# DLRM tower: examples on partitions in three tiles' interaction, and SyncE fetching 128 table rows

### What does this kernel compute?

```python
e = stack([tbl_f[ids[:, f]] for f in range(26)], axis=1)        # 512 x 26 x 64, f32
x = layer_norm(dense_t @ Wd.T, gd, bd)                          # 512 x 128, the dense token
y = layer_norm(einsum('bnd,ed->bne', e, Ws), gs, bs)            # 512 x 26 x 128
y = layer_norm(einsum('bne,pn->bep', y, Wsi), gsi, bsi)         # 26 features mixed to 32, norm over the 32
T = concatenate([x[:, None, :], swapaxes(y, 1, 2)], axis=1)     # 512 x 33 x 128
Z = einsum('bnd,bmd->bnm', T, T)                                # Gram matrix of each example
out = layer_norm(Z[:, TRIL_I, TRIL_J] @ Wl.T, gl, bl)           # 528 pairs -> 512
z = out * mask                                                  # 512 columns, the first 384 not zero
h = relu(concatenate([z, dense_t], axis=1) @ W_top1 + b_top1)   # 512 + 256 rows
h = relu(h @ W_top2 + b_top2)
y = h @ W_top3
```

### What does the change do?

Three parts. First, in tiles 0 to 2 the interaction is computed with the features as the stationary operand and the pair weights streamed 512 columns at a time, so that the examples lie on partitions; the variance is then an accumulated square on ScalarE, its root and reciprocal are 128x1, ScalarE scales the 384 kept outputs, TensorE transposes them in three blocks and ScalarE copies them out for the first top layer. The sum over squares on VectorE, the ones matmul for the variance, the 128x128 reciprocal and the scaling of the first layer go. The last tile keeps the old way. Second, for tile 2 the last group of the second half (128 rows) isn't gathered by GpSimd: SyncE loads the row numbers from SBUF into 16 registers at a time and issues 128 DMAs of one row each; groups 10 to 12 of tile 2 get slots of their own in `rows`, so that GpSimd doesn't wait before the last chunk of tiles 2 and 3. Third, the hand-written orders of TensorE, ScalarE and VectorE are changed throughout.

```diff
+OWN_TILE = TILES - 2
...
-        rows = sb("rows", [P, GROUPS, 2, D_SP])
+        rows = sb("rows", [P, GROUPS + len(PAIRS[CHUNKS - 1]), 2, D_SP])
+        own_sb = sb("own_sb", [1, 2 * P], I32)
...
+        def slot(t, g):
+
+            return g + len(PAIRS[CHUNKS - 1]) if t == OWN_TILE and g in PAIRS[CHUNKS - 1] else g
...
             sp.dma_start(ids_sb[:, :, :], ids).then_inc(ids_in, 16)
+            sp.dma_start(own_sb[:, :], own_ids).then_inc(own_in, 16)
             sp.dma_start(F[:, :], first).then_inc(first_in, 16)
...
+            sp.wait_ge(own_in, 16)
+            g = GROUPS - 1
+            held = [sp.alloc_register(f"held{i}") for i in range(16)]
+
+            def fetch(t, k, p0, landed):
+
+                sp.load(held, own_sb[0:1, k * P + p0:k * P + p0 + 16])
+                for p in range(p0, p0 + 16):
+                    f = (P * g + p) % N_SP
+                    v = sp.snap(held[p - p0])
+                    sp.dma_start(rows[p:p + 1, slot(t, g), 1, :], table[bass.ds(v + starts[f], 1), :])\
+                        .then_inc(landed, 16)
+
+            for p0 in range(0, P, 16):
+                fetch(OWN_TILE, 0, p0, own_landed)
             sp.wait_ge(out_put, TILES)
...
             for t in range(TILES):
                 for m in range(CHUNKS):
-                    if t:
+                    if t and (m < CHUNKS - 1 or t < OWN_TILE):
 
                         pool.wait_ge(mix_done, n(t - 1, min(m + 1, CHUNKS - 1)))
                     for g in PAIRS[m]:
-                        for half in range(2):
+                        for half in range(1 if (t, g) == (OWN_TILE, GROUPS - 1) else 2):
                             c = half * GROUPS + g
                             pool.indirect_dma_start(
-                                out=rows[:, g, half, :], out_offset=None, in_=table,
+                                out=rows[:, slot(t, g), half, :], out_offset=None, in_=table,
...
                 free_after(pe, rt_out, n(t, m) - 1)
-                pe.wait_ge(gathered[m], 32 * len(PAIRS[m]) * (t + 1))
+                pe.wait_ge(gathered[m], 32 * len(PAIRS[m]) * (t + 1) - (16 if m == CHUNKS - 1 and t >= OWN_TILE else 0))
+                if (t, m) == (OWN_TILE, CHUNKS - 1):
+                    pe.wait_ge(own_landed, 16 * P)
...
-            def interact(t, blocks=range(4)):
-
-                to, _, _, _ = places(t)
+            def interact(t, chunks):
+
                 pe.wait_ge(zt_out, t + 1)
                 if t == 0:
                     pe.wait_ge(pairs_ready, PAIR_CHUNKS)
-                for o in blocks:
-                    for c in range(PAIR_CHUNKS):
-                        pe.matmul(to[:, o * P:(o + 1) * P], wp[:, c, o * P:(o + 1) * P], zt[:, c, :],
-                                  start=(c == 0), stop=False)
-                    mm = pe.matmul(to[:, o * P:(o + 1) * P], wf[:, o * P:(o + 1) * P],
-                                   zt[0:EXTRA, PAIR_CHUNKS, :], start=False, stop=True)
-                if 3 in blocks:
-                    mm.then_inc(zc_done, 1)
-
-            def feature_variance(t):
-                _, to_b, _, _ = places(t)
-                pe.wait_ge(z_summed, t + 1)
-                pe.matmul(to_b[:, 0:P], ones[:, :], z_sum[:, :], start=True, stop=True).then_inc(zvar_done, 1)
+                for c in chunks:
+                    pe.matmul(p_a[:, :], zt[:, c, :], wp[:, c, :], start=(c == 0), stop=False)
+                if PAIR_CHUNKS - 1 in chunks:
+                    pe.matmul(p_a[:, :], zt[0:EXTRA, PAIR_CHUNKS, :], wf[:, :], start=False, stop=True).then_inc(zc_done, 1)
+
+            def turn_interactions(t):
+
+                pe.wait_ge(zn_made, t + 1)
+                for k in range(3):
+                    mm = pe.transpose(p_b[:, k * P:(k + 1) * P], zn[:, k * P:(k + 1) * P], ident)
+                mm.then_inc(zn_turned, 1)
...
+            def square_interactions(t):
+
+                act.wait_ge(zc_done, t + 1)
+                act.activation(z_sq[:, :, :].rearrange("p o b -> p (o b)"), p_a[:, :], ACT.Square,
+                               scale=float(MAXD) ** -0.5, accum_out=b_var[:, :]).then_inc(z_squared, 1)
+
+            def example_root(t):
+
+                act.wait_ge(z_squared, t + 1)
+                free_after(act, z_inverted, t)
+                act.activation(b_std[:, :], b_var[:, :], ACT.Sqrt, bias=eps).then_inc(z_rooted, 1)
+
+            def scale_interactions(t):
+
+                act.wait_ge(z_inverted, t + 1)
+                free_after(act, zn_turned, t)
+                act.activation(zn[:, :], p_a[:, 0:DIMS], ACT.Copy, scale=b_inv[:, :]).then_inc(zn_made, 1)
...
-            def sum_squares(t):
-                dve.wait_ge(z_squared, t + 1)
-                free_after(dve, zvar_done, t)
-                dve.tensor_reduce(z_sum[:, :], z_sq[:, :, :].rearrange("p o b -> p b o"), AX.X, ALU.add)\
-                    .then_inc(z_summed, 1)
-
             def invert_deviation(t):
+
                 dve.wait_ge(z_rooted, t + 1)
-                dve.reciprocal(z_inv[:, :], z_std[:, :]).then_inc(z_inverted, 1)
-
-            def scale_first_layer(t):
-
-                to, _, _, _ = places(t)
-                dve.wait_ge(z_inverted, t + 1)
+                free_after(dve, zn_made, t)
+                dve.reciprocal(b_inv[:, :], b_std[:, :]).then_inc(z_inverted, 1)
```

The order of tile 3's last part on TensorE, one of the places where the orders differ:

```diff
             widen(3, 1)
+            interact(2, [0, 1, 2])
             mix_tables(3, 2)
-            interact(2, [1])
             transpose_rows(3, 3)
-            interact(2, [2])
+            interact(2, [3])
             quad_rows(3, 3)
-            interact(2, [3])
+            token_products(3, 1)
             widen(3, 2)
             mix_tables(3, 3)
-            token_products(3, 1)
+            turn_interactions(2)
             widen_last()
-            feature_variance(2)
+            top1(2, [0, 1])
             token_products(3, 2)
-            top1(2, [0, 1, 2, 3])
+            top1(2, [2, 3])
             token_products(3, 3)
             top2(2)
             turn_last_features()
```

More of the change, by code:

```diff
@@ L160, in dlrm_tower @@
         zt = sb("zt", [P, PAIR_CHUNKS + 1, P])
-        zc_loop = sb("zc", [P, 4, P])
+        zc_loop = sb("zc", [P, 3, P])
         zc_last = sb("zc_last", [P, 4, P])
         z_sq = sb("z_sq", [P, 4, P])
-        z_sum = sb("z_sum", [P, P])
+        zn = sb("zn", [P, DIMS])
+        b_var = sb("b_var", [P, 1])
+        b_std = sb("b_std", [P, 1])
+        b_inv = sb("b_inv", [P, 1])
         z_std = sb("z_std", [P, P])
-        z_inv = sb("z_inv", [P, P])
         z_inv_last = sb("z_inv_last", [1, P])
@@ L399, in mix_tables @@
                     lo, hi, j0, j1 = chunk_cols(g, m)
-                    mm = pe.matmul(p_mix[:, lo:hi], rows[:, g, :, :].rearrange("p h d -> p (h d)"),
+                    mm = pe.matmul(p_mix[:, lo:hi], rows[:, slot(t, g), :, :].rearrange("p h d -> p (h d)"),
                                    proj[:, g, j0:j1, :], start=(i == 0), stop=(i == len(NEEDS[m]) - 1),
@@ L579, in _ @@
             top_bias()
+            quad_rows(0, 1)
             mix_tables(0, 0)
-            quad_rows(0, 1)
             turn_bias()
+            widen(0, 0)
             transpose_rows(0, 2)
-            widen(0, 0)
+            extra_weights([0])
             mix_tables(0, 1)
+            extra_weights([1])
             quad_rows(0, 2)
-            extra_weights([0])
-            extra_weights([1])
             extra_weights([2])
             extra_weights([3])
+            token_products(0, 0)
             transpose_rows(0, 3)
@@ L608, in _ @@
             turn_features(0)
+            transpose_rows(1, 2)
             mix_tables(1, 1)
-            transpose_rows(1, 2)
-            interact(0, [0])
+            interact(0, [0, 1, 2])
             quad_rows(1, 2)
-            interact(0, [1])
             widen(1, 1)
+            token_products(1, 0)
+            interact(0, [3])
             transpose_rows(1, 3)
-            token_products(1, 0)
-            interact(0, [2, 3])
             mix_tables(1, 2)
             quad_rows(1, 3)
-            top1(0, [0, 1])
+            token_products(1, 1)
             widen(1, 2)
-            top1(0, [2, 3])
-            token_products(1, 1)
-            feature_variance(0)
+            turn_interactions(0)
             mix_tables(1, 3)
+            top1(0, [0, 1, 2, 3])
             transpose_rows(2, 0)
+            widen(1, 3)
             quad_rows(2, 0)
-            widen(1, 3)
             top2(0)
+            token_products(1, 2)
+            top3(0)
             transpose_rows(2, 1)
-            token_products(1, 2)
             mix_tables(2, 0)
@@ L877, in last_squares @@
                     act.wait_ge(ends_done, 1)
-                    act.wait_ge(z_summed, last)
+                    act.wait_ge(z_squared, last)
                     act.activation(z_sq[:, OUTER[0], :], outer_bank(0), ACT.Square, scale=float(MAXD) ** -0.5)\
@@ L902, in _ @@
             dense_move(1)
```

(194 more changed lines are left out.)

179 lines of the change are left out of this document (70 added, 109 removed).

### What does the profiler show before the change?

The page is one execution under the profiler, slowest core; times in us unless marked ns, Lnnn a source line. Parts: engine busy times, 40 slices in busy tenths (PEclk is TensorE's granted clock), DMA queues, the critical chain, the costliest instruction groups (busy, mean ns, idle before and its releaser), DMA issues.

```text
span 169.0 us, 4675 instructions
## 1 busy us (share of the span) xinstructions
PE 145.3 (86%) x1868; PEld 114.2 (68%) x1868; DVE 114.5 (68%) x223; ACT 100.6 (60%) x223; POOL 98.9 (59%) x109
## 2 busy tenths in 40 slices
PE   1599899899586859999799599998998999969994
PEld 1334426728285739898688299986876896857983
DVE  2289587986765875286988766688777677991250
ACT  3013738788949584366678954866688769633220
POOL 3777777777777777777777777777777400000000
PEclk9999999999959996999999999999999999999999
DMA  5992811111111111111111111111111100000000
GB/s 121 362 365 85 295 31 24 29 31 23 27 33 25 35 23 27 31 27 29 25 27 35 27 30 29 23 35 23 27 35 23 27 0 6 0 6 0 0 4 0
DMA packets 5276, 8.48 MB, mean 50 GB/s; under 512 B 1891, under 2 KB 2277, under 8 KB 5126
## 3 DMA queue, kind: packets, MB, share of 16 engines
q0 software_dynamic: 3328, 3.41, 8.8%
q1 hardware_dynamic: 1926, 4.76, 8.1%
HBM read 8.17 MB, written 0.00 MB: 48 GB/s over the span
## 4 chain that ended last, share of the span: by engine, by line
POOL 51%; PE 20%; issue 18%; DVE 4%; DMA 3%; ACT 2%; DVEq 0%
POOL rows L310 51%; DMA rows<-in_table,idx 2%; PE p_mix L400 2%; PE p_a L466 2%; PE p_a L485 2%; PE p_q L538 2%; PE p_g L438 1%; PE p_rt L556 1%; PE p_b L497 1%; PE p_y L523 1%; DMA ids_sb<-in_ids 1%; PE p_q L389 1%; DVE zb L1249 1%; DVE prod L1202 1%; DVE q_var L1210 1%
## 5 line engine op out<-in xcount | busy, mean ns | idle before, releaser
L310 POOL DMA_INDIRECT rows<-in_table,idx x104 | 98.3, 946 | 31.7 <-issue 31.4
L1226 DVE TENSOR_REDUCE y_var<-sq 128x16 f32<-128x512 f32 x32 | 20.7, 677 | 9.3 <-ACT sq L780 9.2
L400 PE MATMUL p_mix<-proj,rows 128*128 128x192 f32 (+4 forms) x128 | 23.1, 328 | 1.3 <-DVE rows L1219 1.3
L400 PEld LDWEIGHTS p_mix<-proj,rows 128*128 128x128 f32 x128 | 20.7, 204 | 4.6 <-DVE rows L1219 3.0
L780 ACT ACTIVATE sq<-p_y 128x512 f32<-128x512 f32 x30 | 16.6, 595 | 7.8 <-PE p_y L413 7.8
L1240 DVE TENSOR_TENSOR tok<-p_y,y_inv 128x512 f32<-128x512 f32 x30 | 19.6, 685 | 0.5
L413 PE MATMUL p_y<-mix,ws_g 64*128 64x256 f32 x120 | 18.1, 403 | 1.6 <-ACT p_y L751 1.6
L751 ACT ACTIVATE p_y<-seed 128x512 f32<-128x512 f32 x30 | 17.6, 596 | 2.4 <-DVE tok L1240 2.2
L1202 DVE TENSOR_TENSOR prod<-p_q,rows 128x384 f32<-128x384 f32 (+1 forms) x16 | 9.4, 589 | 13.0 <-PE p_q L389 13.0
L389 PE MATMUL p_q<-quad,rows_t 128*128 128x128 f32 x104 | 15.1, 283 | 2.1 <-ACT rows_t L721 2.1
L389 PEld LDWEIGHTS p_q<-quad,rows_t 128*128 128x128 f32 x104 | 13.1, 194 | 2.9 <-ACT rows_t L721 2.8
(11 more groups left out here) (173 smaller groups left out, 224.6 us busy)
## 6 DMA issues: line engine op xcount, KB each, us to landing
rows<-in_table,idx POOLq DMA_INDIRECT x104, 2.4
w<-in_w_top SPq DMA_DIRECT2D x5, 256.0 KB, 3.3
wp<-in_w_pairs SPq DMA_DIRECT2D x1, 1024.0 KB, 8.1
dn<-in_dense SPq DMA_DIRECT2D x1, 512.0 KB, 4.9
w_d<-in_w_top_dense SPq DMA_DIRECT2D x1, 512.0 KB, 6.5
setup_b_sb<-in_setup_b SPq DMA_DIRECT2D x1, 479.0 KB, 6.6
setup_a_sb<-in_setup_a SPq DMA_DIRECT2D x1, 439.0 KB, 5.5
first_sb<-in_first SPq DMA_DIRECT2D x1, 145.0 KB, 2.1
```

Source lines behind the costliest of these rows:

```text
L310: pool.indirect_dma_start(out=rows[:, g, half, :], out_offset=None, in_=table, in_offset=bass.IndirectOffsetOnAxis(ap=idx[:, t, c:c + 1], ...
L400: mm = pe.matmul(p_mix[:, lo:hi], rows[:, g, :, :].rearrange("p h d -> p (h d)"), proj[:, g, j0:j1, :], start=(i == 0), stop=(i == len(NEE ...
L1226: dve.tensor_reduce(y_var[:, half * EX:(half + 1) * EX], sq[:, half * COLS:(half + 1) * COLS].rearrange("p (b q) -> p b q", q=PROJ), AX.X, ...
```

### How fast was the old version?

| | before |
|---|---|
| time, median of 3 | 170.91 us (170.83 to 172.54) |
| the profiled execution | 170.84 us, span 169.0 us |
| TensorE (PE) busy | 145.3 us, 86% |
| VectorE (DVE) busy | 114.5 us, 68% |
| ScalarE (ACT) busy | 100.6 us, 60% |
| GpSimd (POOL) busy | 98.9 us, 59% |
| chain that ended last | POOL 51%, PE 20%, issue 18%, DVE 4%, DMA 3%, ACT 2% |
| granted TensorE clock | 0.98 of full speed |

### What was expected?

GpSimd's gathers bound the kernel until about 130 us, shared with a nearly full TensorE, which bounds it late. Gains of 0.3, 0.7 and 0.4 us sum to 1.4 us, giving 169.5 us, range 167.3 to 174.0.

### What happened to the run time?

Run time went up by 1.5%.

The changed kernel took 174.00 us (173.28 to 174.63, four runs) against 170.99 us (170.83 to 172.54, four runs) of the kernel before on the same chip: ratio 1.0151, 95% interval 1.0087 to 1.0214. It is slower by 1.5%, where 169.5 us was forecast. Every ratio in this text is taken over the runs that lie within 1.5% of the fastest run of their kernel; where that leaves out many runs, the median of all is given beside it.

What follows compares the result with a forecast made beforehand.

Steps and rivals of the forecast that it cites:

- The earlier feature work should fill TensorE's idle time: From 90 to 130 us: work taken off VectorE and ScalarE and earlier feature work fill some of 3.4 us idle, gaining 0.7 us.
- The danger named was the fetch of 128 rows by SyncE: Ahead of the third tile's last chunk: at 0.75 us a row, the last lands near 115 us, TensorE stalls some 8 us.
- One gather less on GpSimd brings little, 0.3 us: After the third tile's last chunk: 1.25 us leaves GpSimd; TensorE reached those rows only at 104.97 us, so 0.3 us arrives.
- The new form gives TensorE nothing by itself: Interaction: same 2,560 columns a tile; three transposes, about 0.4 us, replace one matmul of 0.2 us, so no TensorE gain.
- 0.4 us at the tail: At 148.80 us the scaling of 0.70 us goes, but copies and transpose behind it hold the next stage: 0.4 us gained.

### Why was the prediction wrong?

**The main cause.** Most of the 1.5% by which the changed kernel is slower comes from the new hand-written order of its last part. With only the orders behind about 118 us put back, and the new form of the interaction and the SyncE fetch kept, the ratio to the kernel before fell from 1.0151 (1.0087 to 1.0214) to 1.0018 (0.9963 to 1.0073); by the median of all its twelve runs it was still 0.7% over. From the same start at 115.3 us that part took 38.7 us instead of 41.3.

The largest single item shows in the trace, though it is not the whole: in the changed kernel the step that turns the third tile's pair features stands in TensorE's queue ahead of work that needs no features; TensorE waits 1.94 us for ScalarE's copy there, and then runs at 0.66 of its clock from 129 to 134 us, which is another 1.7 us of full-speed time. The kernel with the old last part waits 0.30 us at that step and keeps the full clock. But with the steps around the features alone put back that wait was 0.71 us and the clock full, and the part still took 40.8 us, as TensorE then waited elsewhere, for scaled and for mixed rows. Shown is the new order of the part as a whole; the share of each move in it is not.

**"The earlier feature work should fill TensorE's idle time", 0.7 us of gain.** This is the step that failed, with its sign. Feature work placed earlier fills a gap only if its inputs are there. TensorE takes its steps in the written order, and the features come by way of VectorE's transpose of 1.31 us and ScalarE's copy of 1.12 us. Over the whole kernel TensorE's waits for the copied rows, the scaled rows and the pair features grew from 6.6 to 14.7 us, while those for gathered rows, 3.7 us, went; its idle time rose from 23.7 to 26.5 us. Nor did it help that VectorE had 6.9 us less to do: what counts is when the one result that TensorE waits for comes. How the loss divides between the single moves is open: moving just the features steps ahead in the kernel before gave 0.9998 (0.9950 to 1.0045), and undoing just these in the changed kernel gave times from 171.55 to 176.76 us.

**The clock was left out of the sum.** The prediction took 3.4 us of TensorE's idle time as room of which 0.7 us could be won, and set no price on making more of it. The changed kernel's trace has a stretch at half clock behind the 1.94 us pause, whose 1.7 us of missing full-speed time are about as long as the pause. The Trainium skill, "TensorE: Matmul & The Clock Gate", Part 1, says that "the default state is throttled, and activity releases the throttle". The trace agrees, with 0.50 granted from 130 to 132 us behind the pause and 1.00 in the same stretch where the pause was 0.30 us. The pause does not decide it alone: the kernel before paused 1.93 us ahead of 62.8 us and was granted 0.55 from 64 to 66 us, and the new form in the old orders paused 1.93 us at the same place and kept 1.00.

**The danger named was the fetch of 128 rows by SyncE, with 178 us if a row took 0.75 us; no cost of it shows.** A row took 0.50 us, under the 0.66 us that it might take, the last was issued at 83.7 us, and TensorE never waited for rows. With the fetch undone and all else as changed the ratio was 1.0126 (1.0015 to 1.0238), no different from the change, and all four runs took 173.31 us or more. The way to a slower kernel was looked for in the part with an unknown price, and lay in the part that looked free.

**One gather less on GpSimd brings little, 0.3 us: nothing speaks against "little", but the 0.3 us were not seen.** The chain left GpSimd altogether and TensorE's 3.7 us of waits for gathered rows went, but TensorE reached the third tile's last chunk at 105.75 us instead of 104.97, later and not earlier, and GpSimd itself once waited 1.4 us for TensorE.

**The new form gives TensorE nothing by itself: right for its work, open for its waits.** TensorE was busy 146.1 us with it and 145.3 without. The three transposes took 0.49 us, the ones matmul that they replace 0.39, not 0.2. In the old orders, with the first top layer ahead of the token products of one chunk, the new form measured 1.0051 (1.0000 to 1.0102), but the median of all twelve runs was 1.9% over; with those token products first it measured 1.0246 (1.0144 to 1.0348). In a trace of either order TensorE waits for a result of ScalarE, 1.26 and 1.97 us, and the clock behind it is low (0.66 from 79 to 84 us, 0.52 from 81 to 84 us). So the time depends on where the form's steps stand, and a cost of up to 2% in the old orders is not ruled out.

**0.4 us at the tail: too much.** From the last token products to the turning of the last features the kernel before took 4.1 us (148.71 to 152.83) and the changed one as much (152.50 to 156.57). With the last part's old order and the new form it took 3.8 us (150.25 to 154.05), so 0.3 us could be had there; with the changed kernel's order it did not arrive.

Left open is the part ahead of 118 us. The changed kernel was there 1.0 us behind the kernel before, about what the kernel with the old last part has left over it. It is not known where this 1.0 us comes from; the long stretch at low clock from 43 to 50 us, 0.55 granted, did not carry it: with the old set-up order that stretch was gone, the same place was reached at the same time, and the ratio was 1.0239 (1.0186 to 1.0291).

### What carries over to other kernels?

Where each engine has a written order, an order is a claim about when inputs arrive: ahead of pricing what a change removes, list for each moved step the chain that feeds it and what is queued behind it. When a kernel is near TensorE's bound, count a pause of 2 us on TensorE as up to twice its length: here 1.94 us of pause had 1.7 us of clock behind it, while other pauses of that length had none. Taking away the one long pause that a trace shows need not win its length back, as others can open in its place. And when parts of a change are tried alone, look for waits that the trial's own placing makes before the part is blamed.

### What did the runs show of the hardware?

A SyncE DMA of one 256-byte row with its address from a register goes out each 0.50 us, with 0.225 us of it the issuing instruction itself; a small one with fixed addresses took 0.33 us to issue. The 128 of them beside GpSimd's gathers did not slow these: 945 ns a gather against 946.

The low clock is no fixed property of a kernel. Runs of the kernel before on one chip with a mean granted clock of 0.98 took 170.38 to 170.96 us, with 0.96 they took 172.12 to 172.80 us, and with 0.97 anything from 170.79 to 172.90 us, a spread nearly as large as the effect of the change.
